# Summing eight factor matrices on TensorE in place of GpSimd, in a two-layer attention and feed-forward kernel

**Profiler page.** The page is one execution under the profiler, slowest core; times in us unless marked ns, Lnnn a source line. Parts: engine busy times, 40 slices in busy tenths (PEclk is TensorE's granted clock), DMA queues, the critical chain, the costliest instruction groups (busy, mean ns, idle before and its releaser), DMA issues.

```text
span 633.5 us, 11020 instructions; the slowest of 8 cores (625.8 to 633.5 us)
## 1 busy us (share of the span) xinstructions
PE 534.3 (84%) x3564; PEld 402.7 (64%) x3564; DVE 434.1 (69%) x1211; ACT 377.2 (60%) x714; POOL 302.6 (48%) x566
## 2 busy tenths in 40 slices
PE   0897989998899899989989989989989788867445
PEld 0365878567776777877868868777767666422132
DVE  2947652785877778687688688675677545589466
ACT  1392455568667757857857855865867455255510
POOL 2000155338547537727818726745854516334440
PEclk9995999799999999999999999999999898899958
DMA  8202020001002002002000001000730000000000
GB/s 224 82 2 100 2 100 2 2 22 80 2 0 101 2 1 101 1 1 100 2 2 34 2 2 34 1 2 1 241 133 2 0 2 0 0 1 1 1 0 17
DMA packets 5752, 22.16 MB, mean 35 GB/s; under 512 B 1216, under 2 KB 2368, under 8 KB 4288
## 3 DMA queue, kind: packets, MB, share of 16 engines
q1 hardware_dynamic: 5168, 20.88, 9.5%
q10 hardware_dynamic: 528, 0.59, 0.5%
HBM read 21.21 MB, written 0.26 MB: 34 GB/s over the span
## 4 chain that ended last, share of the span: by engine, by line
PE 32%; issue 27%; DVE 10%; POOLq 10%; ACT 8%; POOL 5%; DVEq 3%; ACTq 2%; DMA 1%; SPq 0%
PE pS L823 10%; PE pM L823 8%; PE pO L823 6%; PE pT L926 3%; ACT xp L637 3%; DVEq L1279 2%; ACTq L640 2%; ACT stage L603 1%; POOL kx L444 1%; DMA ident<-ident_in 1%; POOLq L453 1%; POOLq L547 1%; POOLq L487 1%; POOLq L455 1%; PE pT L1047 1%
## 5 line engine op out<-in xcount | busy, mean ns | idle before, releaser
L823 PE MATMUL pO<-pT_cross,v 128*128 128x256 f32 (+3 forms) x442 | 95.4, 368 | 0.0
L434 POOL TENSOR_SCALAR nat<-nat,minus_n,rstd_n 128x128 f32<-128x128 f32 x184 | 86.5, 485 | 4.1 <-issue 4.1
L823 PEld LDWEIGHTS pO<-pT_cross,v 128*128 128x128 f32 (+1 forms) x442 | 77.9, 191 | 8.6
L575 ACT ACTIVATE nat<-pM,gsp 128x256 f32<-128x256 f32 x82 | 36.1, 461 | 70.0 <-PE pM L823 68.1
L823 PE MATMUL pS<-kx,qk 128*128 128x512 f16 (+1 forms) x384 | 70.4, 333 | 7.8 <-POOL kx L444 6.6
L926 PE MATMUL pT<-ident,xp 128*128 128x128 f32 (+1 forms) x480 | 66.4, 278 | 11.8 <-DVE xp L1176 6.4
L637 ACT ACTIVATE xp<-pS,nmx,expscale 128x1601 f32<-128x1601 f32 x32 | 53.9, 1686 | 21.2 <-DVE nmx L1176 21.1
L926 PEld LDWEIGHTS pT<-ident,xp 128*128 128x128 f32 (+1 forms) x480 | 55.2, 143 | 15.8 <-DVE xp L1176 7.8
L823 PEld LDWEIGHTS pS<-kx,qk 128*128 128x128 f16 x384 | 34.7, 98 | 45.1 <-POOL kx L444 8.5
L1278 DVE TENSOR_REDUCE mx<-pS 128x1 f32<-128x1601 f32 x32 | 58.1, 1815 | 7.5 <-PE pS L823 7.3
L428 POOL TENSOR_TENSOR vare_n<-mv_q,eps_col 128x10 f32<-128x10 f32 x8 | 1.7, 209 | 123.0 <-DVE mv_q L1268 123.0
(11 more groups left out here) (275 smaller groups left out, 1159.6 us busy)
## 6 DMA issues: line engine op xcount, KB each, us to landing
wraw<-wg SPq DMA_DIRECT2D x8, 1024.0 KB, 5.0
wraw<-wp SPq DMA_DIRECT2D x8, 512.0 KB, 5.8
nat<-factors SPq DMA_DIRECT2D x1, 2048.0 KB, 8.5
nat<-ctx_t SPq DMA_DIRECT2D x2, 800.5 KB, 11.1
w16m<-wsyn SPq DMA_DIRECT2D x1, 1024.0 KB, 5.6
w16m<-wout SPq DMA_DIRECT2D x1, 1024.0 KB, 9.4
stage<-w_small ACTq DMA_DIRECT2D x1, 512.0 KB, 7.8
wraw<-w_small SPq DMA_DIRECT2D x2, 256.0 KB, 8.3
```

What stands on the lines that cost most here:

```text
L434: i = pool.tensor_scalar(rows_[:, r, :], rows_[:, r, :], minus_n[:, r:r + 1], rstd_n[:, r:r + 1], ALU.add, ALU.mult)
L575: return act.activation(o, i, ACT.Copy, scale=scale)
L823: i = pe.matmul(o, a, b, start=first and n == 0, stop=last and n == len(pairs) - 1, skip_group_check=lax)
```

**Old kernel.**

- time, median of 3 runs: 636.77 us (632.85 to 639.69)
- the profiled execution's own time: 635.25 us
- its span: 633.5 us (cores 625.8 to 633.5)
- TensorE busy: 534.3 us (84%)
- VectorE busy: 434.1 us (69%)
- ScalarE busy: 377.2 us (60%)
- GpSimd busy: 302.6 us (48%)

**Computes.**

```python
# layer 0, attention: 8 groups (g), 2 heads each, over 256 tokens of x (self) and 1601 of the context (cross)
x = x + fp8_cross_and_self_attention(layernorm(x), ctx_2048, ...)      # ends in a projection of 32 blocks
# layer 0, ffn: factors is (8, 256, 256)
mixed = einsum('btd,rde->bte', layernorm(x), factors)
x = x + mixed / sqrt(8) + bias
# layer 1, linear attention, then a top-k ffn with ternary weights
x = x + linear_attention(layernorm(x), ctx_2048, ...)
x = layernorm(x + topk_ffn(layernorm(x), ternary(W_syn), ternary(W_out)))*gamma + beta + x
```

**Modification.** GpSimd's seven additions and its scaling are gone. In step 38, behind the first output product of the step and ahead of the turns of step 37, TensorE multiplies the identity with each of the eight matrices (128x512) and accumulates in pM; behind the exponentials of step 38 ScalarE copies pM to fac_sb with the scale 8 ** -0.5.

```diff
--- before.py
+++ after.py
@@ -281,7 +281,7 @@
         fq_in, fq_ready, cat_ready = sem("fq_in"), sem("fq_ready"), sem("cat_ready")
         diag_ready = sem("diag_ready")
 
-        abs_ready, abs_scaled, fac_ready = sem("abs_ready"), sem("abs_scaled"), sem("fac_ready")
+        abs_ready, abs_scaled, fac_full, fac_ready = sem("abs_ready"), sem("abs_scaled"), sem("fac_full"), sem("fac_ready")
         tern_made, syn_ready, wout_ready = sem("tern_made"), sem("syn_ready"), sem("wout_ready")
         lq_ready, lqf_ready, kvbd_ready, att_ready = sem("lq_ready"), sem("lqf_ready"), sem("kvbd_ready"), sem("att_ready")
         z_full, hid_ready, hidT_ready, out_ready = sem("z_full"), sem("hid_ready"), sem("hidT_ready"), sem("out_ready")
@@ -538,16 +538,6 @@
                     normalise(1)
                 if r == 3 and more:
                     normalise(2)
-                if U == STEPS - 2:
-
-                    pool.wait_ge(fac_in, 16)
-                    facf = flat(fac_sb)
-                    pool.tensor_tensor(facf, facs[:, 0, :], facs[:, 1, :], ALU.add)
-                    for n in range(2, 8):
-                        pool.drain()
-                        pool.tensor_tensor(facf, facf, facs[:, n, :], ALU.add)
-                    pool.drain()
-                    pool.tensor_scalar(facf, facf, 8.0 ** -0.5, None, ALU.mult).then_inc(fac_ready, 1)
             for _ in range(2):
                 for s in range(ST):
                     x_rsqrt(s, s + 1)
@@ -750,6 +740,10 @@
                     take_turned(U - 1, 0)
                 if U < STEPS and r not in EXPS_LATE:
                     exps(U)
+                if U == STEPS - 2:
+                    act.wait_ge(fac_full, 1)
+                    copy(flat(fac_sb), pM[:], 8.0 ** -0.5).then_inc(m_free, 1)
+                    act.drain().then_inc(fac_ready, 1)
                 for n, g in items_at(U, 1):
                     item(n, g, 1)
                 if U < STEPS and r in EXPS_LATE:
@@ -1071,6 +1065,11 @@
                 for n, g in items_at(U, 0):
                     item(n, g, 0)
                 outputs(U, 0)
+                if U == STEPS - 2:
+
+                    pe.wait_ge(fac_in, 16)
+                    reuse(m_free)
+                    product(pM[:], [(ident[:], facs[:, n, :]) for n in range(8)]).then_inc(fac_full, 1)
                 if turns:
                     turn(U - 1, 0)
                 for n, g in items_at(U, 1):
```

**Forecast.** From the last scores on, TensorE was taken as the bound: 3.6 + 1.0 us for TensorE, less 3 us of idle time filled and 0.7 of clock, about 1 us slower, so 637.7 us, range 633.5 to 641.5.

**Effect.** New time over old: 1.0037, so close to no change.

The changed kernel takes 638.35 us (median of 20 runs, 636.48 to 640.63) against 636.75 us of the kernel before (20 runs). The ratio is 1.0037, with a 95% interval of 1.0022 to 1.0052: 1.4 to 3.3 us slower.

The account below looks back on a forecast made before the run.

Parts of the forecast that it names:

- the additions stall VectorE and so hold up the last scores: Near the last group's end: GpSimd slows VectorE's small operations to 1.3 us from 0.23; undisturbed, the last maximum starts 5 us earlier.
- eight products take 3.6 us: On TensorE between unit 3's scores and unit 2's turns: eight float32 products of 128x512 at 0.46 us each.
- About 1 us more for the hand-over of the bank pM: Ahead of the last scores: the sum of magnitudes uses pM and waits for its copy, made behind the exponentials.
- the products act by delaying the exponentials, which release the last scores: At unit 3: ScalarE copies the first turned tile before the exponentials, so these and the last scores come 3.5 us later.
- 3 us of idle time filled: On TensorE, nearly idle from 496.9 us until the last unit's turns: 3 us taken off the added time.
- 0.7 us of clock: At the last unit's 13 transposes, 0.25 us each against 0.13 before: with TensorE busy up to them, about 0.7 us returns.
- The last turns 1.7 us later: On TensorE after the last scores: the last unit's turns begin near 502.5 us in place of 500.8.

**Why the prediction was right on the time and wrong on its largest term.**

The main cause of the measured +0.37% is that the sum costs more of TensorE's time than it gives back to VectorE. TensorE stands in line there: with neither sum in the kernel, the stretch from the scores of unit 3 to the last projection takes 28.8 us; with the products alone (the changed kernel) 36.3, with GpSimd's additions alone (the kernel before) 33.4, with both 36.4. So the products cost 7.5 us, the additions had cost 4.6, and the difference is the loss of 2.9 us. The two don't add up: with the products in, leaving the additions out does not shorten the stretch (36.3 us on six of eight cores with and without them).

- **That the additions stall VectorE and so hold up the last scores: right.** The small operations go from 1.33 to 0.23 us when GpSimd no longer adds. With the additions left out and nothing in their place the last maximum starts 5.2 us sooner (2.88 us behind the start of its scores in place of 8.07) and the kernel takes 0.9885 of the time (0.9838 to 0.9932). The last turns gain only 2.9 of the 5.2 us, as TensorE's output product then holds them. The Trainium skill ("SBUF — State Buffer", "Who interferes with whom") has VectorE and GpSimd share a pair of ports: where VectorE's instruction is in a mode that uses two ports, as tensor_scalar can be, one of the two engines holds the pair for a whole instruction and the other blocks. By that rule, the trace agrees: the 0.23 us operation, a tensor_scalar, takes about as long as one addition of GpSimd (1.27 us, one every 1.4), while the maximum over the scores, which is no such instruction, keeps its 1.83 us beside an addition.
- **That eight products take 3.6 us: wrong, and the largest error.** They take 7.03. The price was read from the row of idle products, "x6, 2.74 us", as 0.46 us a product. But that row counts instructions, and each float32 product is two of them: the row was three products of 0.91 us, and the change shows as x16. With four products instead of eight, 3.60 us and eight instructions, the last scores came 3.4 us earlier. The Trainium skill ("FP8 and Floating Point Precision", "TensorE Precision Notes") gives true float32 four passes through the array; 4 x 512 columns at 2.4 GHz is an estimate of 0.85 us, and the trace has 0.88.
- **About 1 us more for the hand-over of the bank pM, which the products and the sum of the weights' magnitudes share: right in size.** With the sum of the magnitudes moved ahead of the products, the last scores came 1.02 us earlier. 7.03 us of products and 1.02 of hand-over, less 0.45 us of overlap, are the 7.60 us by which the last scores came later. Of the 0.45, 0.16 is the overlap of the products with the turns behind them (6.87 us from start to start); the rest is not broken down.
- **That the products act by delaying the exponentials, which release the last scores: seen in the trace, but not what the cost hangs on.** The exponentials do start 6.6 us later, where 3.5 were forecast. With the products moved behind the turns, the exponentials keep their time, and the last scores still came only 0.5 us sooner (one profiled execution). What counts is that every later instruction of TensorE queues behind 7 us of products.
- **3 us of idle time filled: right.** The time from the diagonal products to the last turns fell from 4.90 to 1.96 us, 2.94 less.
- **0.7 us of clock: too small.** The forecast's own two rates, 0.25 and 0.13 us for each of 13 transposes, give about 1.5 us and not 0.7, and it let the lower clock end with the turns. Without the idle time before them the turns went from 2.92 to 2.01 us and the output products behind them from 10.80 to 9.97, 1.7 us in the mean of the cores. On five of the eight cores the lower clock reached into the output products (11.4 to 11.5 us on four and 10.7 on one, in place of 9.97), which the rows of the slowest core, on which the forecast rested, did not show.
- **The last turns 1.7 us later: they came 4.7 us later,** 7.60 of delay less 2.94 of idle time: 3.0 us more than forecast, the 3.4 by which the products were priced too low less 0.45 of overlap.
- **The time: in the range, 638.35 against 637.7 us, in part by luck.** Forecast was 3.6 + 1.0 - 3.0 - 0.7, about 1 us; the timelines give 7.03 + 1.02 - 0.45 - 2.94 - 1.74 = +2.9 us to the last projection, and the measured ratio stands for 1.4 to 3.3 us. The products were priced 3.4 us too low, and 1.5 us of that was made good by two smaller errors the other way (1.0 of clock, 0.45 of overlap); a range of 8 us held either sum. Had the products cost 3.6 us, as forecast, the change would have been about even: with four products in place of eight the stretch took 0.5 us less than before, and the time was 0.9997 of it (0.9952 to 1.0042).

**What to carry to other kernels.**

Before pricing work on TensorE from a row, check what the row counts: float32 products appear as two instructions each, so find the source loop (three calls, x6) and divide by its number of calls. Moving work from an engine with slack to one without pays only if it takes less time on the path than the contention it removes; here 7.5 us of products replaced 4.6 us of stall, although GpSimd's own 11.4 us of additions and scaling look like the larger number. When a stall leaves TensorE idle for some microseconds, count the half clock after it as part of the stall, and look at all cores for it.

One place was not tried. Around the last projection the kernel runs idle products of the same shape and type, one of 1.02 us (x2) and then three of 2.74 us (x6), before it reads the sum. Half of the eight products could stand where these do, if a bank is free for them there and the copy out of it is in time; that this would take their 3.5 us off the path is an estimate from the rows and not measured.

**What the runs showed of the hardware that was not expected.**

A gain ahead of the last projection can be given back behind it, where the clock differs from core to core. The same tail of instructions, from the last projection to the end, took 116.9 to 123.0 us. In the kernel before with three idle products ahead of its last turns, 6 of 8 cores took 122.8 to 123.0 us and two 116.9. Windows of core 5, span 626.8 us (tail 116.95), in that run:

```profile
524.00:528.00 4.00, 3.85 (x26) 3.42 (x26) 4.00 (x2) 1.39 (x4) 3.86 (x2) 1.00 0.00 0
...
536.00:540.00 4.00, 3.91 (x15) 2.58 (x14) 2.07 (x6) 0.53 (x2) 0.74 (x2) 1.00 0.02 4
```

and of core 1 (tail 122.98):

```profile
524.00:528.00 4.00, 4.00 (x18) 3.70 (x17) 3.92 (x2) 0.95 (x2) 3.86 (x3) 0.58 0.00 0
...
536.00:540.00 4.00, 3.92 (x10) 2.29 (x10) 0.85 (x3) 0.77 (x2) 0.00 (x0) 0.50 0.00 0
```

The columns are those of the stretches above; the granted clock is the third number from the end. The two cores' VectorE rows run in step up to 524 us (core 1 0.5 us ahead); then core 1, at the lower level for most of the first stretch and all of the second, is 4.3 us behind by 541 and 6.0 by 553, and stays there. From 520 to 524 us TensorE was busy for 1.56 us on the one and 1.57 us on the other, so what decides which core drops is not seen in these traces. That the clock makes the whole difference is argued from these rows; no run isolates it. It is why one profiled execution can't judge a change of 3 us by its span, and why the stretch was used here.
